# Reordering the instruction queues of ScalarE, GpSimd and VectorE in the FP4 feed-forward stage of a two-stage sequence kernel

**Trace summary.** One profiled execution on the slowest core, in us unless ns is written; L12 is line 12 of the kernel. 1 busy time (PEld: TensorE's weight loads), 2 busy tenths in 40 slices (PEclk: granted clock), 3 DMA queues, 4 the chain that ended last, 5 costly groups with the idle time before them and its releaser, 6 DMA issues. The chain is left out here.

```text
span 7954.0 us, 76769 instructions
## 1 busy us (share of the span) xinstructions
PE 6382.8 (80%) x21028; PEld 2485.5 (31%) x21028; DVE 7712.4 (97%) x7155; ACT 5649.6 (71%) x9845; POOL 7365.2 (93%) x3828
## 2 busy tenths in 40 slices
PE   6788787888878877888888878888878877874998
PEld 2223332333323322233323323233322322221555
DVE  8999999999999999999999999999999999996887
ACT  5777777777777777777777777777777777773454
POOL 3999999999999999999999999999999999995776
PEclk7999989999899899998989999998999999987999
DMA  6444554554545544555545444455545445452110
GB/s 186 120 120 114 120 121 116 124 129 116 124 117 122 120 120 117 120 128 122 122 115 125 118 116 120 117 136 120 123 116 121 114 119 120 116 123 65 39 40 32
DMA packets 568086, 909.35 MB, mean 114 GB/s; under 512 B 60416, under 2 KB 202240, under 8 KB 566400
## 3 DMA queue, kind: packets, MB, share of 16 engines
q1 hardware_dynamic: 567680, 904.74, 46.5%
HBM read 715.55 MB, written 188.94 MB: 114 GB/s over the span
## 5 line engine op out<-in xcount | busy, mean ns | idle before, releaser
L926 POOL TENSOR_TENSOR hc<-h,crep 128x1024 f32<-128x1024 f32 x2048 | 4780.9, 2363 | 225.6 <-PE acc L483 181.0
L1081 DVE TENSOR_TENSOR_SCAN h<-dA,carry,bu 128x512 f32<-128x512 f32 x3072 | 3678.4, 1261 | 25.6 <-POOL hc L926 23.5
L636 ACT ACTIVATE dA<-drep,cur 128x512 f32<-128x512 f32 x4096 | 2621.1, 713 | 0.3 <-issue 0.3
L1066 DVE TENSOR_TENSOR bu<-durep,B_all 128x1024 f32<-128x1024 f32 x2048 | 2391.4, 1214 | 21.7 <-PE B_all L464 12.3
L464 PE MATMUL B_all<-dtc,spread_b 128*128 128x512 f32 x2048 | 1270.3, 706 | 1083.2 <-DVE bu L1066 1079.9
L483 PE MATMUL acc<-hc,gather 128*32 128x512 f32 x8192 | 1316.8, 696 | 111.9 <-ACT sums L755 92.5
L645 ACT COPY carry<-h 128x4 f32<-128x4 f32 x1023 | 199.9, 195 | 1394.1 <-DVE h L1081 1391.8
L1081 DVE TENSOR_TENSOR_SCAN h<-dA,bu 128x512 f32<-128x512 f32 x1024 | 1164.9, 1200 | 18.2 <-POOL hc L926 10.4
L507 PE MATMUL work<-xT,inw 128*128 128x512 f32 x2048 | 996.6, 626 | 121.0 <-ACT x_res L745 107.3
L517 PE MATMUL work<-xs,taps 128*128 128x512 f32 x2048 | 945.6, 604 | 3.4 <-ACT xs L673 3.4
L464 PEld LDWEIGHTS B_all<-dtc,spread_b 128*128 128x128 f32 x2048 | 365.9, 205 | 1769.4 <-DVE bu L1066 1646.8
(11 more groups left out here) (180 smaller groups left out, 7215.7 us busy)
## 6 DMA issues: line engine op xcount, KB each, us to landing
drep<-delta_dram SPq DMA_DIRECT2D x1024, 256.0 KB, 5.6
durep<-du_dram SPq DMA_DIRECT2D x1024, 256.0 KB, 8.3
crep<-c_dram SPq DMA_DIRECT2D x1024, 64.0 KB, 2.6
delta_dram<-za SPq DMA_DIRECT2D x64, 768.0 KB, 3.5
du_dram<-relu SPq DMA_DIRECT2D x64, 768.0 KB, 3.8
x_res<-xbuf SPq DMA_DIRECT2D x64, 512.0 KB, 4.5
xbuf<-x_res SPq DMA_DIRECT2D x64, 512.0 KB, 2.9
xc<-xbuf SPq DMA_DIRECT2D x63, 512.0 KB, 4.4
```

The source lines that it names most:

```text
L636: act.activation(dA[:, 4 * (s % 2) + k, :], drep[q % 2][:, k, :], ACT.Exp, scale=cur[:, p_, 4 * s + k:4 * s + k + 1]).then_inc(da_ready, 1)
L926: pool.tensor_tensor(hc[:, pair, :], h[:, pair, :], crep[:, j:j + 1, :].to_broadcast([P, 2, T]), ALU.mult).then_inc(hc_ready, 1)
L1066: dve.tensor_tensor(bu[:, 2 * k:2 * k + 2, :], durep[q % 2][:, 2 * k:2 * k + 2, :], B_all[:].unsqueeze(1).to_broadcast([P, 2, T]), ALU.mul ...
L1081: dve.tensor_tensor_scan(h[:, r, :], dA[:, r, :], bu[:, k, :], start, ALU.mult, ALU.add).then_inc(scanned, 1)
```

**Starting point.**

| | before |
|---|---|
| median of 3 runs | 7960.54 us |
| profiled execution | 7955.78 us, span 7954.0 us |
| mean granted TensorE clock | 0.915 |
| feed-forward stage, first to last `f_hid` | 7334.9 to 7928.3 us |
| 7600 to 7700 us: PE / DVE / ACT / POOL busy | 92.17 / 86.47 / 50.91 / 70.24 us |
| 7600 to 7700 us: granted clock | 0.98 |
| 7400 to 7900 us: DVE idle before `f_qa_amax`, until ACT's `f_xn` | 39.9 us, 13 times |
| 7400 to 7900 us: TensorE idle before `f_xTp`, until POOL's `f_xq` | 24.7 us, 14 times |
| 7400 to 7900 us: TensorE idle before `f_down`, until ACT's `f_hqT` | 17.8 us, 13 times |

**Reference program.**

```python
GRID = [0.0, 0.5, 1.0, 1.5, 2.0, 3.0, 4.0, 6.0]
MID = [0.25, 0.75, 1.25, 1.75, 2.5, 3.5, 5.0]

def fp4_quant_dequant(x):                  # blocks of 16 along the last dim
    scale = max(max|block| / 6.0, 1e-12)
    q = GRID[searchsorted(MID, |x / scale|)] * sign(x) * scale

def fp4_linear(x, w):
    return einsum('bsk,nk->bsn', fp4_quant_dequant(x), fp4_quant_dequant(w))

x = x + mamba_layers(layernorm(x))         # x: 4 x 2048 x 256, 4 layers
xn = layernorm(x)
h = silu(fp4_linear(xn, w_gate)) * fp4_linear(xn, w_up)      # 704 wide
x = x + fp4_linear(h, w_down)
```

**Change tried.** Only the order of instructions in the feed-forward stage changes; no operation is added or dropped, and TensorE's and SyncE's queues are untouched.

- VectorE: the exponent, `shift` and `unshift` of the tile before now stand together ahead of this tile's `hidden`. Before, `hidden` and the scales came first, and the exponent of a tile closed its own turn. The statistics of the next chunk are taken in its turn 0 instead of one chunk earlier, between exponent and `shift`; the pieces of `qa` move one turn later.
- ScalarE: `magic` of the tile before moves ahead of Silu; the normalisation moves from the end of turn 0 to ahead of Silu in turn 1; in turn 0 `guess_root`, with its two table loads, stands ahead of `copy_xT`; `qa.magic` moves to turn 2.
- GpSimd: the residual addition and the multiplication of the tile before come first in a turn, the division last; `qa.divide` moves to turn 2 and `add_x2` to turn 3, ahead of that turn's division.

```diff
--- before.py
+++ after.py
@@ -1514,28 +1514,29 @@
                     at = before(g, t, 3)
                     if at is not None:
                         hidden_turned(*at)
+                    at = before(g, t, 1)
+                    if at is not None:
+                        qh.magic(act, at[1], at[0] % 2, minus_magic[:])
                     if t == 0:
                         keep_x2(g, par_)
+                    if t == 1 and not is_last(g):
+                        normalise(g + 1, 1 - par_)
                     act.wait_ge(S["gated"], tau + 1)
                     if positive(tau - 1):
                         act.wait_ge(S["hid_ready"], tau - 1)
                     act.activation(sg[:, t % 2], gu[:, 0:IN], ACT.Silu).then_inc(S["silu_done"], 1)
-                    at = before(g, t, 1)
-                    if at is not None:
-                        qh.magic(act, at[1], at[0] % 2, minus_magic[:])
+                    if t == 0 and not is_last(g):
+                        guess_root(g + 1)
+                    if t == 2 and not is_last(g):
+                        qa.magic(act, g + 1, 0, minus_magic[:])
                     if t < NT - 1 or not is_last(g):
                         copy_xT(t + 1, tau + 1)
-                    if t == 0 and not is_last(g):
-                        guess_root(g + 1)
-                        normalise(g + 1, 1 - par_)
-                    if t == 1 and not is_last(g):
-                        qa.magic(act, g + 1, 0, minus_magic[:])
 
             turns(act, turn)
             last = NTAU - 1
             copy_res(0, last - 3, CH - 1)
+            hidden_turned(1, last - 2)
             qh.magic(act, last, last % 2, minus_magic[:])
-            hidden_turned(1, last - 2)
             copy_res(1, last - 2, CH - 1)
             hidden_turned(2, last - 1)
             copy_res(2, last - 1, CH - 1)
@@ -1593,25 +1594,26 @@
                 nxt, other = g + 1, 1 - par_
                 for t in range(NT):
                     tau = NT * g + t
-                    if t == 0 and not is_last(g):
-                        variance(nxt)
-                    if t == 1 and not is_last(g):
-                        qa.divide(pool, nxt, 0, flat_xn)
-                    if t == 2 and not (isinstance(g, int) and g >= CH - 2):
-                        add_x2(g + 2, par_)
-                    if t == 3 and not is_last(g):
-                        quantise_x(nxt, other)
-                    qh.divide(pool, tau, t % 2, hid[:, t % 2])
-                    if t == 0 and not is_last(g):
-                        newton_step(nxt)
                     if at_least(g, 1):
                         pool.wait_ge(S["res_copied"], tau - NT + 1)
                         if t == 0:
                             pool.wait_ge(S["x2_kept"], g)
                         pool.tensor_tensor(res[:, t], res[:, t], x2[:, other, t], ALU.add).then_inc(S["res_ready"], 1)
+                    if not is_last(g):
+                        if t == 2:
+                            qa.divide(pool, nxt, 0, flat_xn)
+                        if t == 3:
+                            quantise_x(nxt, other)
                     at = before(g, t, 1)
                     if at is not None:
                         quantise_h(*at)
+                    if t == 0 and not is_last(g):
+                        variance(nxt)
+                    if t == 3 and not (isinstance(g, int) and g >= CH - 2):
+                        add_x2(g + 2, par_)
+                    qh.divide(pool, tau, t % 2, hid[:, t % 2])
+                    if t == 0 and not is_last(g):
+                        newton_step(nxt)
 
             turns(pool, turn)
             last = NTAU - 1
@@ -1649,9 +1651,6 @@
             qa.exponent(dve, 0, 0)
             qa.shift(dve, 0, 0)
             qa.unshift(dve, 0, 0)
-            statistics(1, 1)
-            dve.wait_ge(S["stats"], 2)
-            moments()
 
             def hidden(t, tau):
                 dve.wait_ge(S["silu_done"], tau + 1)
@@ -1661,35 +1660,41 @@
                 dve.tensor_tensor(hid[:, t % 2], sg[:, t % 2], gu[:, IN:2 * IN], ALU.mult).then_inc(S["hid_ready"], 1)
 
             def turn(g, par_):
-                nxt = g + 1
+                nxt, other = g + 1, 1 - par_
                 for t in range(NT):
                     tau = NT * g + t
+                    at = before(g, t, 1)
+                    if at is not None:
+                        qh.exponent(dve, at[1], at[0] % 2)
+                    if not is_last(g):
+                        if t == 0:
+                            statistics(nxt, other)
+                        if t == 3:
+                            qa.unshift(dve, nxt, 0)
+                    if at is not None:
+                        qh.shift(dve, at[1], at[0] % 2)
+                        if t == 0 and not is_last(g):
+                            dve.wait_ge(S["stats"], nxt + 1)
+                        qh.unshift(dve, at[1], at[0] % 2)
+                    if not is_last(g):
+                        if t == 0:
+                            if at is None:
+                                dve.wait_ge(S["stats"], nxt + 1)
+                            moments()
+                        if t == 2:
+                            qa.exponent(dve, nxt, 0)
                     hidden(t, tau)
                     dve.wait_ge(S["hid_ready"], tau + 1)
                     qh.scales(dve, tau, t % 2, hid[:, t % 2])
-                    if t == 1 and not is_last(g):
-                        qa.exponent(dve, nxt, 0)
-                    at = before(g, t, 1)
-                    if at is not None:
-                        qh.shift(dve, at[1], at[0] % 2)
-                        qh.unshift(dve, at[1], at[0] % 2)
-                    ahead = t == 3 and not (isinstance(g, int) and g >= CH - 2)
-                    if ahead:
-                        statistics(g + 2, par_)
-                        dve.wait_ge(S["stats"], g + 3)
-                    qh.exponent(dve, tau, t % 2)
-                    if ahead:
-                        moments()
                     if not is_last(g):
-                        if t == 0:
+                        if t == 1:
                             scales_x(nxt)
-                        if t == 1:
+                        if t == 2:
                             qa.shift(dve, nxt, 0)
-                        if t == 2:
-                            qa.unshift(dve, nxt, 0)
 
             turns(dve, turn)
             last = NTAU - 1
+            qh.exponent(dve, last, last % 2)
             qh.shift(dve, last, last % 2)
             qh.unshift(dve, last, last % 2)
```

**Estimate beforehand.** A serial chain for each feed-forward tile was taken as the bound: 30 us a chunk, 40.5 with once-a-chunk terms, taken as 40.0; 2.3 us more times 15.5 chunks is 36 us, giving 7996 us, range 7950 to 8032.

**Outcome.** Change in run time: +0.53%.

The kernel after takes 8001.62 us (median of 5 runs, 7994.17 to 8004.74) against 7959.98 us before: 41.6 us longer, ratio 1.0053 with a 95% interval of 1.0042 to 1.0063. The profiled execution spans 7995.6 us against 7954.0.

A forecast was written before the change was run, and what follows sets the result against it.

The forecast's parts named there:

- Step 1: Feed-forward stage: VectorE's second rounding step (1.95 us against 0.83) and GpSimd's division (1.90, at best 1.39) seem mutually exclusive.
- Step 2: Feed-forward tiles: each becomes one serial chain of 7.5 us, 30 us a chunk; contention falls about 1.1 us.
- Step 3: Turn 3, once a chunk: GpSimd's addition ahead of the division adds 2.4 us to the chain.
- Step 4: Once a chunk: the normalisation ahead of Silu adds 1.3 us on top of the chain.
- Step 5: Feed-forward stage: TensorE needs 34.1 us a chunk, against 40.0 forecast for the chunk, so it waits more.
- The strongest way to the other side: Chain overlaps more, TensorE's transpose waits (about 3.1 us a chunk) mostly vanish: 35.5 us a chunk, 7926 us; faster 0.18.

**Why the prediction of 7996 us was right, and which of its steps missed.**

The forecast was a slowdown of 36 us to 7996 us (range 7950 to 8032, chance of slower 0.69); measured were 8001.6 us. Direction and size held, the main mechanism only in part: that the total came so near is in part luck, as steps 2 and 4 show.

**The main cause.** Once a chunk, ScalarE copies the transposed input that releases TensorE's gate matmuls of tile 1. The change puts this copy behind the root guess with its two table loads, and at the same time makes Silu ahead of it late. TensorE then stands idle 4.4 us a chunk, its next matmuls run 6.4 to 8.1 us instead of 4.9 at a lower granted clock, and VectorE waits for them, 30.3 us in a stretch of 500. With the copy alone moved ahead of the root guess the kernel took 7969.0 us, 32.6 us less, about three quarters of the loss. Silu is late because of the rounding of the tile before: VectorE's and GpSimd's chain through it carries a 2.34 us addition of GpSimd, and with that addition alone moved to where GpSimd was idle the kernel took 7969.3 us. With both it took 7958.1 us, ratio to before 1.0002 (0.9992 to 1.0012). So undoing these two placements takes back the whole loss. They act together: beside the other's repair, the late copy costs 11.2 us and the addition 10.9, and the remaining 21 us arise only where both are present. And both need the new order around them: in the kernel before, the copy behind the root guess costs nothing (7956.24 against 7956.75 us).

**Step 1, VectorE and GpSimd exclude each other on some operations: held.** The division went from a median of 1.902 to 1.387 us when VectorE no longer rounds beside it. The Trainium skill, "SBUF — State Buffer", section "Who interferes with whom", says that VectorE's operations with two SBUF inputs contend with a GpSimd instruction that reads SBUF, and that for those in a two-port mode whoever issues first keeps the port pair shared with GpSimd while the other "fully blocks". The traces agree: beside the 2.34 us addition that began first, VectorE's scale step of 44 elements lasted 2.12 us instead of 0.18, while the block maximum, a reduction, kept its median of 0.886 us in every kernel, beside the addition too.

**Step 2, each tile becomes one serial chain, 30 us a chunk: the chain is there, but it is not what the time was lost on.** In the forecast it was one chain of 7.5 us for each tile, with only 1.1 us of contention in return. In the kernel after VectorE waits 52.5 us for divisions and 22.8 us for constants in 500, 6.1 us a chunk. Nearly all of it is paid back: the 3.4 us of waits a chunk that it had before are gone, and its busy time, part of which was blocking, fell by 2.3 us. From 7400 to 7900 us:

| kernel | VectorE busy | its waits | us a chunk |
|---|---|---|---|
| before | 443.2 | 45.3 | 37.7 |
| after | 384.0 | 105.6 | 40.4 |
| after, copy early | 404.2 | 84.8 | 38.7 |
| after, addition in turn 1 | 380.2 | 108.9 | 38.8 |
| after, both | 403.0 | 85.8 | 38.1 |

An engine is either busy or waiting, so the two add up to nearly 500 us in every row; what tells is how much of each a chunk holds. From before to after the busy time goes from 33.4 to 31.1 us a chunk and the waits from 3.4 to 8.5. In the last kernel the chain is still serial, yet a chunk holds 30.7 us of busy time instead of 33.4 and 6.5 us of waits instead of 3.4: some 0.4 us a chunk, 7 us in all, of which the shorter end gives 5.2 back. The contention relief, taken as 1.1 us on the second rounding step of a tile, was 0.5 (mean 1.79 to 1.30 us), none on the first (1.13 to 1.17), and 1.2 us on each of the two rounding steps of the chunk's own input (2.40 to 1.16 and 1.21).

**Step 3, the addition ahead of the division of turn 3, 2.4 us a chunk: held in size, by another path.** Moved to turn 1 it gave 32.3 us, 2.3 for each of 14; with the copy early too, it gave only 10.9 us more. It does not hold up the division on GpSimd, which sits idle for 0.80 us between the two and waits for VectorE; it holds up VectorE's scale step beside it, 2.12 us instead of 0.18.

**Step 4, the normalisation ahead of Silu, 1.3 us a chunk: missed, and a term was missing beside it.** With the copy early, VectorE waits 0.43 us a chunk for that Silu. What held VectorE up in this place was the copy behind the root guess: 2.5 us a chunk of waiting (30.3 us in 12 chunks), 32.6 us in time. The copy's new place stood in the change, and the prediction gave it no price. The total came out near because the rest was sized too dearly by about as much: forecast without the copy were 40.0 us a chunk, measured with the copy early 38.7, and the late copy brings it to 40.4. That the two misses nearly cancel is luck.

**Step 5, TensorE waits more: held, but as a result, not as a link.** It was said that TensorE would only follow. In fact its late matmuls, at the lower clock, are a link of the ring through which VectorE waits.

**The strongest way to the other side, TensorE's waits vanish: they did, and were replaced.** Its idle time before the input transposes (24.7 us in 500 until GpSimd's result) and before the projection (17.8 us until ScalarE's copy) went, and 52.5 us before the gate matmuls came.

**What was not forecast:** the end is 5.2 us shorter, 20.5 us instead of 25.7 from the start of the last hidden product. The change also swaps two instructions at the end of ScalarE's queue, so that the copy of a transposed hidden tile no longer stands behind the last rounding constant. Before and after (start us, duration us):

```profile
7934.75 0.88 ACT L1250 ACTIVATE f_f_qh_ex<-f_f_qh_ex,f_minus_magic 128x704 f32<-128x704 f32 x1 [3.34 <-DVE f_f_qh_ex L1244]
7935.54 0.67 ACT L1482 COPY f_hqT<-f_hT 128x640 f32<-128x640 f32 x1
...
7936.42 4.58 PE L1427 MATMUL f_down<-f_wdT,f_hqT 128*128 128x256 f32 x12 [4.62 <-ACT f_hqT L1483]
```

```profile
7978.63 0.69 ACT L1482 COPY f_hqT<-f_hT 128x640 f32<-128x640 f32 x1 [0.44 <-PE f_hT L1388]
...
7979.53 3.05 PE L1427 MATMUL f_down<-f_wdT,f_hqT 128*128 128x256 f32 x12 [0.94 <-ACT f_hqT L1483]
...
7980.37 0.88 ACT L1250 ACTIVATE f_f_qh_ex<-f_f_qh_ex,f_minus_magic 128x704 f32<-128x704 f32 x1 [0.89 <-DVE f_f_qh_ex L1244]
```

TensorE is idle for 0.94 us instead of 4.62 and its projection takes 3.05 us instead of 4.58, together the 5.2 us. The kernel with VectorE's and GpSimd's overlap put back has the same end of 20.5 us, so it does not come from the new order of the rounding. No kernel had the swap alone.

**What stays open:** the overlapped order on VectorE and GpSimd, put back under the new ScalarE order, gave nothing (8003.2 us), and with the constant behind Silu too it took 7992.3 us; there Silu of tile 1 comes 3.67 us late behind the normalisation. No kernel had the overlap and the normalisation behind Silu, so what the new place of the normalisation costs in that order is not shown. How the 32.6 us of the copy split between the idle time itself and the lower clock after it was not measured either: after the idle time the matmuls took 1.4 to 3.1 us longer than 4.96, and VectorE's wait for them is 2.5 us a chunk, so the clock may well hold more than half of that wait (an estimate from these rows).

**What to carry to other kernels.**

When queues are reordered, price for each moved instruction who is released by it, not only what stands in front of it: a 0.37 us copy behind two table loads and a wait weighed more than a serial chain over four engine handovers. Time in which one engine is blocked by another can show as busy time or as a wait, so compare both for one unit of work, here a chunk, and not the waits alone. Single repairs within one ring need not add up: two of 32 us gave 43.5 together, as the idle time that one used was made by the other's fault.

**What the runs showed of the hardware.**

- TensorE's granted clock, at one of its two levels (1.2 and 2.4 GHz), fell behind short idle stretches in a stage in which it was busy for 442 of 500 us: after 4.37 us of idle the twelve gate matmuls took 6.4 to 8.1 us instead of 4.9, with a mean granted clock of 0.63 in one such stretch of 9 us and 0.81 in another. In the kernel with both repairs, after 2.36 us of idle, they took 4.96 us once and 6.66 us another time (granted clock 1.00 and 0.79 around them), and with the copy alone early they took 6.5 to 6.7 us behind only 0.55 us of idle in every second chunk. So the idle time just before does not decide it alone.
- A table load cost 1.28 us each time, and the copy behind the second one started 0.01 us after it: two loads, the logarithm, the exponential and a 1.0 us wait between them took 4.0 us. The Trainium skill, "ScalarE: Activation LUTs", section "What ACT_TABLE_LOAD costs", puts the load at about 1283 ns, as here, and a drain of about 1380 ns on top, 2.66 us for each switch. No such drain shows in these traces, with 0.02 us between the end of Silu and the first load; the measurement decides.
